# Masked cross-attention: probabilities split in SBUF and turned by DMA transposes; sums and weights of three other layers

**Profiler page.** The page is one execution under the profiler, slowest core; times in us unless marked ns, Lnnn a source line. Parts: engine busy times, 40 slices in busy tenths (PEclk is TensorE's granted clock), DMA queues, the critical chain, the costliest instruction groups (busy, mean ns, idle before and its releaser), DMA issues. The chain is left out here.

```text
span 3177.0 us, 72083 instructions
## 1 busy us (share of the span) xinstructions
PE 2808.8 (88%) x25739; PEld 2153.6 (68%) x25739; DVE 2260.2 (71%) x5489; ACT 1880.5 (59%) x3629; POOL 1712.1 (54%) x1840
## 2 busy tenths in 40 slices
PE   7969999798999885896787899899999799998998
PEld 5757775456888565674565555688888677776665
DVE  5567764675888632885786677677777688888787
ACT  3346763355667422564676556466666588886675
POOL 2122211223555455554874376688888598887800
PEclk9989999799999976998899999999999999999999
DMA  4010001000000444000001632000000000001000
GB/s 165 1 23 12 13 11 67 7 1 8 10 7 5 140 119 97 6 6 23 16 16 28 241 92 69 3 1 0 0 0 0 6 9 5 5 5 47 24 1 27
DMA packets 94943, 104.66 MB, mean 33 GB/s; under 512 B 40492, under 2 KB 81900, under 8 KB 91759
## 3 DMA queue, kind: packets, MB, share of 16 engines
q1 hardware_dynamic: 90104, 96.09, 9.7%
q0 software_dynamic: 4608, 5.57, 1.1%
HBM read 80.84 MB, written 13.71 MB: 30 GB/s over the span
## 5 line engine op out<-in xcount | busy, mean ns | idle before, releaser
L2232 PE MATMUL bank<-l3a_ln_xnT,far 128*128 128x128 f16 x3072 | 194.4, 220 | 1.8 <-POOL l3a_ln_xnT L2046 1.8
L2232 PEld LDWEIGHTS bank<-l3a_ln_xnT,far 128*128 128x128 f16 x3072 | 181.7, 99 | 3.3 <-POOL l3a_ln_xnT L2046 2.2
L877 PE MATMUL bank<-l2f_xnT,l2f_wi 128*128 128x512 f16 x672 | 156.5, 381 | 7.0 <-POOLq L741 6.4
L3569 PE MATMUL bank<-l0x_v,l0x_pT 128*128 128x128 f32 x1024 | 134.7, 280 | 3.2 <-ACT l0x_pT L3997 1.5
L3569 PEld LDWEIGHTS bank<-l0x_v,l0x_pT 128*128 128x128 f32 x1024 | 127.7, 193 | 13.8 <-issue 4.7
L1226 PE MATMUL bank<-l3f_xnT,near 128*128 128x512 f16 x480 | 120.6, 389 | 6.9 <-DVE l3f_xnT L1011 3.5
L3163 POOL TENSOR_TENSOR l1x_prob<-l1x_prob,l1x_srec 128x512 f32<-128x512 f32 x64 | 66.6, 1041 | 105.7 <-DVE l1x_srec L2926 105.7
L1241 PE MATMUL bank<-near,l3f_h 128*128 128x256 f16 x960 | 119.0, 274 | 4.7 <-DVE l3f_h L1016 2.1
L877 PEld LDWEIGHTS bank<-l2f_xnT,l2f_wi 128*128 128x128 f16 x672 | 65.2, 98 | 77.8 <-POOLq L741 9.9
L1241 PEld LDWEIGHTS bank<-near,l3f_h 128*128 128x128 f16 x960 | 94.0, 98 | 33.8 <-DVE l3f_h L1016 4.0
L3857 DVE TENSOR_REDUCE l0x_smax<-bank 128x4 f32<-128x512 f32 x128 | 86.2, 685 | 32.7 <-PE bank L3511 30.5
(11 more groups left out here) (743 smaller groups left out, 9404.7 us busy)
## 6 DMA issues: line engine op xcount, KB each, us to landing
far<-in_l1f_in SPq DMA_DIRECT2D x32, 256.0 KB, 3.9
l2f_front<-l2f_shares SPq DMA_DIRECT2D x5, 1024.0 KB, 4.4
sums<-near SPq DMA_DIRECT2D x2, 2176.0 KB, 18.7
far<-in_l1f_down SPq DMA_DIRECT2D x32, 128.0 KB, 4.2
far<-sums SPq DMA_DIRECT2D x8, 512.0 KB, 7.4
l2f_wi<-in_l2f_in SPq DMA_DIRECT2D x14, 256.0 KB, 6.1
far<-l0x_kT SPq DMA_DIRECT2D x64, 48.0 KB
far<-l2x_kT SPq DMA_DIRECT2D x32, 96.0 KB
```

The lines of the kernel that those rows point to most:

```text
L877: last = nc.tensor.matmul(bank[:, :], wi16[n % 2][p][:, a, k, :], xnT[q][:, k, 512 * g:512 * g + 512], start=(k + p + q == 0), stop=(k == ...
L2232: last = nc.tensor.matmul(bank[:, P * j:P * j + P], w(k, 512 * c + P * j, P, p), norm.xnT[u][q][:, k, :], start=(k + p + q == 0), stop=(k ...
L3569: last = nc.tensor.matmul(b_o[:, at:at + P], pT[f % 3][:, j, :], v_all[b % NV][:, hv:hv + P], start=True, stop=True)
```

**Starting point.**

| what | value |
|---|---|
| measured time, median of 3 (range) | 3186.46 us (3185.35 to 3189.64) |
| profiled execution: its time, its span | 3178.78 us, 3177.0 us |
| TensorE matmul busy | 2808.8 us, 88% |
| VectorE busy | 2260.2 us, 71% |
| ScalarE busy | 1880.5 us, 59% |
| GpSimd busy | 1712.1 us, 54% |
| mean granted TensorE clock | 0.951 |
| `l1x` slot to slot, by the exponential's first and last start, 762.3 and 1057.8 us over 63 steps | 4.69 us |
| `l1x` head sums, one 128x512 matmul in the stretch 850 to 950 us (65 of them, 17.6 us busy) | 379 ns from start to end |
| `l3x` exponential on one head | 460 ns (x256) |
| `l3x` sum over 128x512 on VectorE | 676 ns |
| plain loads of 256 KB (`in_l1f_in`), issue to landing | 3.9 us |

**Reference program.**

```python
def L1_attn(x, Wq, bq, Wk, bk, Wv, bv, Wo, bo):      # 16 query heads in 4 groups, width 16, causal
    q, k, v = heads(x @ Wq + bq, 16), heads(x @ Wk + bk, 4), heads(x @ Wv + bv, 4)
    q, k = rope(q), rope(k)
    scores = einsum('bhgnd,bhsd->bhns', q.reshape(B, 4, 4, T, d), k) / sqrt(d)   # the g = 4 queries are summed
    y = einsum('bhns,bhsd->bhnd', softmax(where(causal, scores, -inf)), v)
    return y.reshape(B, T, 64) @ Wo + bo

def L1_xattn(x, ctx, mask, Wq, Wk, Wv, Wo):          # 16 heads of width 128, 128 context tokens of width 128
    q, k, v = heads(x @ Wq, 16), heads(ctx @ Wk, 8), heads(ctx @ Wv, 8)
    scores = where(mask, q @ repeat(k, 2).T / sqrt(128), -inf)
    return (nan_to_num(softmax(scores)) @ repeat(v, 2)) @ Wo

def L2_xattn(x, ctx, ...):                           # 16 heads of width 16
    q, k, kd = layernorm per head of the projections of x, ctx[main], ctx[dca]
    return (attn(q, k, v) + weight * attn(q, kd, vd)) @ Wo + bo

def L3_xattn(x, ctx, Wq, Wk, Wv, Wo, gq, gk):        # 16 heads of width 128
    q, k, v = rmsnorm(x @ Wq) * gq, rmsnorm(ctx @ Wk) * gk, ctx @ Wv
    return (softmax(q @ k.T / sqrt(128)) @ v) @ Wo
```

**Change tried.** In `l1x` ScalarE writes the upper 16-bit half of the divided probabilities from SBUF into `p16`, GpSimd writes the lower half beside it, and SyncE issues one DMA transpose of the 128 x 1024 tile into `pT`; TensorE's four transposes and the two reads of PSUM by ScalarE and VectorE are gone. The transpose has 256 KB and two buffers. In `l3x` each of the four exponentials also accumulates its row's sum, and VectorE's reduction is gone. In `l1a` the four query weights (and biases) of a group are summed once, ahead of the batches, so that the projection has 192 columns in place of 384, and the rotation runs in two multiplications and one sum. In `l2x` the query and key sides are written by one instruction, and so are both parts of the output's division. The diff, cut to its core:

```diff
@@ -2662,9 +2662,17 @@
         two = lambda n, w=512, dtype=F32: [sb(f"{n}{i}", [P, w], dtype) for i in range(2)]
         q32, prob = sb("q32", [P, 512]), two("prob")
         qT = [two(f"qT{u}", 512, F16) for u in range(2)]
-        pT = [two(f"pT{u}", 512, F16) for u in range(2)]
+        if merged:
+            p16 = [sb(f"p16{u}", [P, 2 * HC, P], F16) for u in range(2)]
+            pT = [sb(f"pT{u}", [P, 2 * HC, P], F16) for u in range(2)]
+            p_hi, p_split, p_cleared = sem("p_hi"), sem("p_split"), sem("p_cleared")
+            c_freed = sem("c_freed")
+            p_turned = [sem(f"p_turned{u}") for u in range(2)]
+        else:
+            pT = [two(f"pT{u}", 512, F16) for u in range(2)]
+            p_turned, pT_hi, pT_lo = sem("p_turned"), sem("pT_hi"), sem("pT_lo")
         oT = [two(f"oT{u}", 512, F16) for u in range(2)]
-        smax, ssum = sb("smax", [P, HC]), sb("ssum", [P, HC])
+        smax, ssum = sb("smax", [P, HC]), two("ssum", HC)
         srec = two("srec", HC)
         cT, c = two("cT", P), two("c", P)
...
@@ -2723,6 +2732,25 @@
                                  ).then_inc(ctx_in[u], 16)
                 load(0, 0)
                 load(1, 1)
+
+                def slot(b, u, c_):
+                    pr = behind(b, u, c_, K_P, NC)
+                    if c_ == 0 and behind(b, u, c_, 0, NC) and not (isinstance(b, int) and b < 2):
+                        sp.wait_ge(c_split, b - 1)
+                        sp.sem_inc(c_freed, 1)
+                        load(b, u)
+                    if pr:
+                        b, u, c_, f = pr
+                        sp.wait_ge(p_split, f + 1)
+                        sp.sem_inc(p_cleared, 1)
+                        since(sp, o_made, f - 1)
+                        sp.sem_inc(p_cleared, 1)
+                        sp.dma_start_transpose(pT[c_ % 2][:, :, :], p16[c_ % 2][:, :, :].rearrange("p h k -> p (h k)")
+                                               ).then_inc(p_turned[c_ % 2], 16)
+
+                if merged:
+                    run_slots(sp, slot, NC, 2, K_O)
+                    return
                 with sp.Fori(1, NB // 2) as i:
                     for u in range(2):
                         sp.wait_ge(c_split, 2 * i + u - 1)
...
@@ -2812,12 +2840,17 @@
 
                 def heads_out(it):
                     b, u, c_, f = it
-                    pe.wait_ge(pT_lo, f + 1)
+                    if merged:
+                        pe.wait_ge(p_turned[c_ % 2], turns(b, c_) + 16)
+                    else:
+                        pe.wait_ge(pT_lo, f + 1)
                     since(pe, o_lo, f)
                     if c_ == 0:
                         pe.wait_ge(c_split, b + 1)
                     for p, q in HALVES:
-                        last = nc.tensor.matmul(b_o[:, :], c16[u][p][:, :], pT[c_ % 2][q][:, :],
+                        turned = pT[c_ % 2][:, HC * q:HC * q + HC, :].rearrange("p h k -> p (h k)") if merged else (
+                            pT[c_ % 2][q][:, :])
+                        last = nc.tensor.matmul(b_o[:, :], c16[u][p][:, :], turned,
                                                 start=(p + q == 0), stop=(p == 1))
                     last.then_inc(o_made, 1)
 
...
@@ -2837,8 +2870,6 @@
                 def slot(b, u, c_):
                     proj, sc, ex, pr, ho, ou = (behind(b, u, c_, k, NC) for k in (K_PROJ, K_S, K_E, K_P, K_H, K_O))
                     if merged:
-                        if pr:
-                            turn_probs(pr)
                         if proj:
                             project_q(proj)
...
@@ -2921,9 +2952,10 @@
                 def sums(it):
                     b, u, c_, f = it
                     dve.wait_ge(e_ready, f + 1)
-                    nc.vector.tensor_reduce(ssum[:, :], heads(prob[c_ % 2][:, :]), AX.X, ALU.add)
-                    dve.drain()
-                    nc.vector.reciprocal(srec[c_ % 2][:, :], ssum[:, :]).then_inc(sum_ready, 1)
+                    if merged:
+                        nc.vector.tensor_reduce(ssum[c_ % 2][:, :], heads(prob[c_ % 2][:, :]), AX.X, ALU.add)
+                        dve.drain()
+                    nc.vector.reciprocal(srec[c_ % 2][:, :], ssum[c_ % 2][:, :]).then_inc(sum_ready, 1)
 
                 def less_max(it):
...
@@ -3062,7 +3092,7 @@
                 def exponentials(it):
                     b, u, c_, f = it
                     act.wait_ge(d_ready if merged else less_ready, f + 1)
-                    since(act, p_turned, f - 1)
+                    since(act, p_split if merged else p_turned, f - 1)
                     if merged:
                         nc.scalar.activation(prob[c_ % 2][:, :], dif[c_ % 2][:, :], ACT.Exp, scale=SCALE
                                              ).then_inc(e_ready, 1)
@@ -3070,7 +3100,8 @@
                     for j in range(HC):
                         at = slice(P * j, P * j + P)
                         last = nc.scalar.activation(prob[c_ % 2][:, at], b_s[:, at], ACT.Exp,
-                                                    bias=less[c_ % 2][:, j:j + 1], scale=q_rr[c_ % 2][:, j:j + 1])
+                                                    bias=less[c_ % 2][:, j:j + 1], scale=q_rr[c_ % 2][:, j:j + 1],
+                                                    accum_out=ssum[c_ % 2][:, j:j + 1])
                     last.then_inc(e_ready, 1)
 
                 def key_squares(it):
...
                                          ).then_inc(kT_hi, 1)
+
+                def upper_probs(it):
+                    b, u, c_, f = it
+                    act.wait_ge(p_ready, f + 1)
+                    since(act, p_turned[c_ % 2], turns(b, c_))
+                    nc.scalar.copy(p16[c_ % 2][:, 0:HC, :], heads(prob[c_ % 2][:, :])).then_inc(p_hi, 1)
 
                 def keep_probs(it):
...
@@ -3128,7 +3165,7 @@
                         if ex:
                             exponentials(ex)
                         if pr:
-                            keep_probs(pr)
+                            upper_probs(pr)
                     else:
                         kk, kt = behind(b, u, c_, K_K, NC), behind(b, u, c_, K_T, NC)
                         if pr:
...
+                def lower_probs(it):
+                    b, u, c_, f = it
+                    pool.wait_ge(p_hi, f + 1)
+                    nc.gpsimd.tensor_tensor(p16[c_ % 2][:, HC:, :], heads(prob[c_ % 2][:, :]), p16[c_ % 2][:, 0:HC, :],
+                                            ALU.subtract).then_inc(p_split, 1)
+
                 def split_squares(it):
                     b, u, c_, f = it
...
                     if merged:
+                        if pr:
+                            lower_probs(pr)
                         if ex:
                             divide(ex)
                         if ln and c_ == 0:
...
@@ -3637,6 +3684,9 @@
                         keys = weights["kv"].rearrange("p k (h a d) -> p (k h) a d", a=2, d=HD)[:, :, 0, :]
                         centre(by_head(weights["q"]), 32)
                         centre(keys, 32)
+                    if kind == "summed":
+                        for k in range(KD):
+                            sum_groups(wide_w["q"][:, k, :], weights["q"][:, k, :])
                     dve.drain().then_inc(centred, 1)
                     for n, (key, w) in enumerate(wide_w.items()):
...
+                def sum_groups(to, w):
+                    nc.vector.tensor_reduce(to[:, 0:64].rearrange("p (h d) -> p h d", h=4),
+                                            w[:, 0:D].rearrange("p (h g d) -> p h d g", h=4, g=4), AX.X, ALU.add)
+                    nc.vector.tensor_copy(to[:, 64:], w[:, D:])
+
                 def tables_part():
                     dve.wait_ge(tables_in, 16 * sum(len(t[2]) for t in tables.values()))
+                    if kind == "summed":
+                        sum_groups(bias, consts["bias"])
                     if causal:
                         nc.vector.tensor_copy(ident_b[:, :], core.ident[:, :])
...
                 def summed(b, stage):
                     if stage == 1:
                         return summed_turned(b)
                     dve.wait_ge(q_made, b + 1)
                     after(dve, v_kept, b - 1)
-                    nc.vector.scalar_tensor_tensor(raws[b % 2][:, :], b_q[:, 0:384], 1.0 / W_SCALE, consts["bias"][:, :],
+                    nc.vector.scalar_tensor_tensor(raws[b % 2][:, :], b_q[:, 0:QW], 1.0 / W_SCALE, bias[:, :],
                                                    ALU.mult, ALU.add).then_inc(q_read, 1)
 
                 def summed_turned(b):
                     dve.drain()
-                    nc.vector.tensor_reduce(pair[:, 0, :, :], raws[b % 2][:, 0:D].rearrange("p (h g d) -> p h d g", h=4, g=4),
-                                            AX.X, ALU.add)
-                    nc.vector.tensor_copy(pair[:, 1, :, :], raws[b % 2][:, D:D + 64].rearrange("p (h d) -> p h d", h=4))
-                    dve.drain()
```

(85 more changed lines are left out.)

1 line of the change is left out of this document (added).

**Forecast.** The prediction took TensorE, busy for 287.28 of 290 us in the masked layer's steady part, as the bound. Its terms summed to 3186 - 25 - 8 - 5 - 2 = 3146 us; it forecast 3148 us, range 3115 to 3240 us.

**After the run.** Faster: a run takes 0.79% less time than it did.

The changed kernel took 3157.78 us (median of 4, 3156.3 to 3164.6) against 3185.9 us before (median of 4, 3175.82 to 3189.64): ratio 0.9921, 95% interval 0.9894 to 0.9948, so about 25 us faster by the ratio. The profiled execution has a span of 3162.8 us against 3177.0 us.

What follows compares the result with a forecast made beforehand.

Steps and rivals of the forecast that it cites:

- largest term: Masked layer: 25 us less over 64 slots, from a slot of 4.3 us with a DMA transpose of 4.5 us.
- TensorE stays just ahead of GpSimd: Masked layer: with one more split GpSimd needs 3.8 us a slot, against a TensorE slot of 4.1 us.
- the transposes' worth: Masked layer: taking four TensorE transposes from each slot saves 0.60 us a slot, 38 us over 64 slots.
- the landing's price: Masked layer: the 256 KB DMA transpose, priced by no row, takes T of about 4.5 us; plain transfers land in 3.9.
- the loop through it: Masked layer: head sums to landed transpose close a loop over two slots, so a slot is at least (4.1 + T) / 2.
- The danger named for the slow side: Masked layer: transpose takes 8 us, slot becomes 6.05 us, layer loses 86 us, kernel about 3257 us; slower overall: chance 0.29.
- the gain spent only at 5.3 us: Masked layer: a DMA transpose of T = 5.3 us gives back all of the gain.
- Layer 1's projection: Layer 1's projection: 384 to 192 columns halves 23.5 us, of which 8 us count, as the layer is not all TensorE.
- The last cross-attention's 5 us: Last cross-attention: VectorE loses 676 ns a slot, ending most of TensorE's 18.4 us stand before the scores; 5 us gained.
- The other small layers' 2 us: Small layers other than layer 1's projection: together they give 2 us.

**Why the prediction was right as a whole and wrong in its largest term.**

The prediction was 3148 us, 38 us faster, in a range of 3115 to 3240; measured were 3157.78 us, about 25 us by the ratio 0.9921. The direction and the range held; two thirds of the gain came, and its parts are not those of the sum. **The kernel is faster because TensorE has less to do in two layers**: in the traces the masked cross-attention gave 7.7 us, where TensorE no longer turns the probabilities, and layer 1's self-attention 8.4 us, where its projection has half the columns. With 2.2 us of the second layer's cross-attention and 1.0 us of the last one that is 19 us; the ratio's interval allows 17 to 34. (The prediction's terms sum to 3146 us, 2 us below its forecast.)

- **The masked layer was to give 25 us and gave about 8.** This is the term that was mis-sized. In the traces the layer went from 330.4 to 322.7 us; with the masked layer alone put back and the rest of the change kept, it took 331.3 us and the kernel 3169.83 us (ratio 0.9954 against 0.9921). The step that failed was "TensorE stays just ahead of GpSimd": GpSimd's mean load did fit (82% busy), but its order did not. GpSimd now splits the probabilities too, 1.16 us in each slot (the layer's 64 steps of four heads), and that pushed back its split of the normalised tokens, for which TensorE then stood 14.0 us over 13 batches. **This wait is the main reason the masked layer gave so little**: with that one GpSimd instruction moved from the end of its slot to the front, the layer took 307.1 us in place of 322.7, and the kernel 3147.4 us, ratio 0.9895. That the layer then gives 23.3 us, close to the forecast 25, is luck as to the number: the prediction took the transposes' worth too high and the landing's price too high, and the two offset each other.
- **The four transposes were priced at their busy time, 0.60 us a slot, and that was too much.** Busy time counts each matmul to its modelled end, but the next ones start earlier. Between the same points of two batches TensorE took 18.93 us before and 17.12 us with the transposes and the wait gone, 0.45 us a slot (0.42 by the mean slots, 4.69 and 4.27 us); the layer's ceiling was 27 to 29 us and not 38.
- **The DMA transpose was priced too dear, and the loop through it didn't bind.** The prediction had a slot take at least half of a loop: head sums, their copy, exponential, the two halves, 0.3 us of signals, 4.1 us in all, then the transpose, taken as 4.5 us. The transpose took 3.1 us from issue to landing of the 256 KB (3.4 us from the end of the lower half), which makes (4.1 + 3.1) / 2 = 3.6 us. The mean slot was 4.53 us, and in the steady stretch the trace has no wait of TensorE for a landing. The danger named for the slow side was real in kind: with a second transpose put ahead of each real one, the real one landed 1.3 us later, 4.4 us by the prediction's count, TensorE waited for a landing 16 times in 250 us (10.4 us), the layer took 341.1 us and the kernel 3175.79 us. That layer is 10.7 us longer than before the change, where the prediction had the gain spent only at 5.3 us; so its loop also leaves something out, and what that is stays open. The transpose fitted with little room. The Trainium skill ("DMA: Bandwidth & Descriptors", rules for kernel authors) says to issue a DMA early and wait for it late, and this case agrees: in the steady stretch all of the 3.1 us lay behind other work.
- **The tail of the pipeline grew.** After the last exponential the layer's engines needed 11.6 us before (1057.80 to the next layer's first load at 1069.38 us) and 14.2 us after (1035.43 to 1049.65), as there each slot waits for upper half, lower half and landing with nothing else to do. The prediction had no term for it: 2.6 us.
- **Layer 1's projection was right.** 8 us were counted for half the columns; the layer went from 146.2 to 137.8 us, and with it alone put back it took 146.3 us and the kernel 3170.54 us (ratio 0.9959). The run also puts back VectorE's longer work in this layer, but TensorE's waits for VectorE differ by 1.2 us only, and 96 matmuls of 251 ns in place of 326 ns are 7.2 us. By the traces this part is worth as much as the masked layer; by the ratios the two are worth 12 and 10 us, each within about 10 us either way, which doesn't tell them apart.
- **The last cross-attention's 5 us did not come.** It was right that VectorE held up the scores; that wait went from 15.3 us to 0.6 us. But TensorE then waited 16.5 us for the divided probabilities, and the layer went from 429.5 to 428.5 us (429.4 us with VectorE's sums put back alone). The missing term is the next wait in line, for GpSimd: in all 28 of these waits the reciprocal of the sum had been ready for 1.5 us, and the division began as GpSimd's instruction ahead of it ended. The sum itself isn't free either, but cheap: a read of 204 ns follows each exponential and overlaps the next, 0.38 us a slot for four.
- **The other small layers' 2 us** are in size what the trace shows: the second layer's cross-attention went from 259.1 to 256.9 us. With all the small layers' edits undone it took 262.0 us, so that it can be up to 5 us.

**What to carry to other kernels.**

When work moves to an engine that has room on average, look at the order of its queue: find every product of that engine that another engine waits for, and ask how much later each comes. One instruction moved into an idle gap shortened the layer by 15.6 us in the traces, twice what the whole masked change had brought. When a wait is taken away, look for the one that would have ended next: in the last cross-attention it was as long. Price the removal of pipelined matmuls by the distance between the starts of the groups around them, not by busy time, and price an accumulated sum in the same way: its read of 204 ns added 0.1 us.

**What the runs showed of the hardware beyond that.**

VectorE's one-row 16-bit copy (`l1x_mrow_b`, 1x512) went from a median of 281 ns before to 972 ns, with the same operands. In the changed kernel one such copy starts at 902.44 us, 0.32 us after a GpSimd split of 1.16 us began, and ends at 903.41 us, 0.14 us after the split did; all 15 that start beside such a split end 0.14 to 0.15 us after it, and the first of the layer, beside which GpSimd does nothing, takes 275 ns. In the kernel before it starts ahead of GpSimd's division and is not held up (start us, us, engine, line, operation):

```profile
...
900.51 0.28 DVE L2992 COPY l1x_mrow_b<-l1x_mrow 1x512 bf16 x1
...
900.64 1.05 POOL L3163 TENSOR_TENSOR l1x_prob<-l1x_prob,l1x_srec 128x512 f32<-128x512 f32 x1 [1.93 <-DVE l1x_srec L2926]
...
```

The normalised tokens (`l1x_ln_xn`, 128x256) show the same in both kernels: 0.40 to 0.41 us with GpSimd idle, and beside GpSimd's split of the queries they end 0.15 us after it, 14 times before and 14 times after. Their median went from 562 to 950 ns because they now start earlier in that split. So the VectorE instruction that starts second is done only when GpSimd's is, and the DMA transposes, which the kernel before doesn't have, aren't the cause. The Trainium skill ("GPSIMD Engine Reference", Specifications) has GpSimd share its SBUF interfaces with VectorE, with contention for VectorE instructions in a two-port mode or with two SBUF inputs. This case agrees as far as the wait goes; in which mode these two ran no trace shows. VectorE's maxima and differences, which read PSUM, stayed at 691 to 692 ns beside the same GpSimd work. The price here was small, one of each a batch, about 1.1 us of VectorE time that nobody waited for in the steady stretch.

A DMA transpose of a 128 x 1024 tile of 16-bit values held SyncE's queue for 1.24 us in the median and landed 3.1 us after its issue, 64 times between 3.0 and 3.8 us.
